# A graph layer on eight cores: order of the last two tiles, place of two jumps, rectified rows in PSUM

## The diff under test

There are three parts. TensorE works the last step like the others, all matmuls with `h_hi` first, and then those with `h_lo`, bank by bank. VectorE makes its jump after the last `h_lo` and before the first `g_lo`; ScalarE makes it right after it has issued its two loads, so that all its computing lies behind it. The rectified rows of the first three blocks are written to the PSUM banks 2, 3 and 4 instead of SBUF; only the general path copies them to SBUF, and it isn't entered here.

```diff
+        own["h2_acc"] = [psum[:, bank, :] for bank in (2, 3, C)]
...
+            for b in range(len(BLOCKS) - 1):
+                ins = nc.vector.tensor_copy(own["h2"][:, b, :], own["h2_acc"][b])
+            ins.then_inc(h2_kept, 1)
+            for engine in engines:
+                engine.wait_ge(h2_kept, 1)
...
+        h2_acc = own["h2_acc"]
...
+        def act_loads(act):
+            load_first_x(act, 1)
+            load_adj(0, act)
+
...
-            load_first_x(act, 1)
-            load_adj(0, act)
             act.wait_ge(constants, 1)
...
-                nc.scalar.activation(h2[:, b, :], x1[:, b, :], ACT.Relu, bias=nmr[:, T + b:T + b + 1],
+                nc.scalar.activation(h2_acc[b], x1[:, b, :], ACT.Relu, bias=nmr[:, T + b:T + b + 1],
...
+        def dve_rows(dve):
...
+            def add_rows(b):
+                dve.wait_ge(h2_made, b + 1)
+                nc.vector.tensor_tensor(rows_out[:, b, :], h2_acc[b], x1[:, b, :], ALU.add).then_inc(rows_made[b], 1)
...
             for c in range(C):
                 dve.wait_ge(g_hi_made, c + 1)
                 nc.vector.scalar_tensor_tensor(out=g_lo[:, c, :], in0=g_acc[c], scalar=G_SCALE / (ADJ_SCALE * H_SCALE),
                                                in1=g_hi[:, c, :], op0=ALU.mult,
                                                op1=ALU.subtract).then_inc(g_lo_made, 1)
-
-        def dve_rows(dve):
...
-            for s, (t, n) in enumerate(STEPS[:-1]):
+            for s, (t, n) in enumerate(STEPS):
                 pe.wait_ge(h_hi_made, s + 1)
                 pe.wait_ge(a_lo_made, s + 1)
                 for k in range(t, t + n):
                     for c in range(C):
                         times_high(k, c)
                 pe.wait_ge(h_lo_made, s + 1)
-                for k in range(t, t + n):
+                if s + 1 < len(STEPS):
+                    for k in range(t, t + n):
+                        for c in range(C):
+                            mm = times_low(k, c)
+                    mm.then_inc(tile_used, 1)
+                else:
                     for c in range(C):
-                        mm = times_low(k, c)
-                mm.then_inc(tile_used, 1)
-            t, n = STEPS[-1]
-            pe.wait_ge(a_lo_made, len(STEPS))
-            pe.wait_ge(h_lo_made, len(STEPS))
-            for c in range(C):
-                for k in range(t, t + n):
-                    times_high(k, c)
-                    mm = times_low(k, c)
-                mm.then_inc(g_done, 1)
+                        for k in range(t, t + n):
+                            mm = times_low(k, c)
+                        mm.then_inc(g_done, 1)
...
         sync_loads(nc.sync)
         pool_tiles(nc.gpsimd)
-        act_tiles(nc.scalar)
+        act_loads(nc.scalar)
         dve_tiles(nc.vector)
         pe_products(nc.tensor)
...
         def finish_rows():
             sync_stores(nc.sync)
             pool_rows(nc.gpsimd)
+            act_tiles(nc.scalar)
             act_rows(nc.scalar)
             dve_rows(nc.vector)
             pe_flag(nc.tensor)
```

More of the change, by code:

```diff
@@ L70, in gnn_kernel @@
         psum = ctx.enter_context(nc.psum_tensor("psum", [P, 8, BANK], F32))
+        own["h2_acc"] = [psum[:, bank, :] for bank in (2, 3, C)]
         stored = [ctx.enter_context(nc.semaphore(f"stored{b}")) for b in range(len(BLOCKS))]
         flag_made = ctx.enter_context(nc.semaphore("flag_made"))
+        h2_kept = ctx.enter_context(nc.semaphore("h2_kept"))
         engines = (nc.sync, nc.gpsimd, nc.scalar, nc.vector, nc.tensor)
@@ L416, in add_rows @@
                 dve.wait_ge(h2_made, b + 1)
-                nc.vector.tensor_tensor(rows_out[:, b, :], h2[:, b, :], x1[:, b, :], ALU.add).then_inc(rows_made[b], 1)
+                nc.vector.tensor_tensor(rows_out[:, b, :], h2_acc[b], x1[:, b, :], ALU.add).then_inc(rows_made[b], 1)
             def variance(b, n):
@@ L421, in variance @@
                 nc.vector.bn_aggr(mv[:, T + b, :], parts).then_inc(var_done, 1)
+            for c in range(C):
+                dve.wait_ge(g_hi_made, c + 1)
+                nc.vector.scalar_tensor_tensor(out=g_lo[:, c, :], in0=g_acc[c], scalar=G_SCALE / (ADJ_SCALE * H_SCALE),
+                                               in1=g_hi[:, c, :], op0=ALU.mult,
+                                               op1=ALU.subtract).then_inc(g_lo_made, 1)
             dve.wait_ge(bias_added, len(BLOCKS))
```

## What the kernel has to compute

```python
h = jnp.maximum(_layernorm(x, axis=-1), 0.0)          # x: 3327 x 512
x = x + (adj @ (h @ weight) + bias)                   # adj: 3327 x 3327, weight: 512 x 512
h = jnp.maximum(_layernorm(x, axis=-1), 0.0)
x = x + _L1_gnn_ref(h, adj, pairs, Wq, bq, Wk, bk)
```

## Where the time went without the edit

| | before |
|---|---|
| median of 3 executions | 88.41 us (87.86 to 88.61) |
| the profiled execution | 88.47 us |
| span from its first to its last instruction, slowest core | 87.0 us |
| spans of the 8 cores | 85.7 to 87.0 us |
| busy: TensorE, VectorE, ScalarE, GpSimd | 74.1, 60.8, 61.9, 43.7 us |
| TensorE's granted clock, 60 to 82 us | 1.00 |

### One profiled run, no edit

How to read it: one execution, slowest core, us unless ns; L and a number is a source line. 1 busy time by engine, 2 the same in 40 slices (tenths; PEclk the granted TensorE clock), 3 DMA queues, 4 the chain that set the end, 5 groups by cost and what they waited for, 6 DMA issues and landing times.

```text
span 87.0 us, 1544 instructions; the slowest of 8 cores (85.7 to 87.0 us)
## 1 busy us (share of the span) xinstructions
PE 74.1 (85%) x390; PEld 38.7 (44%) x390; DVE 60.8 (70%) x110; ACT 61.9 (71%) x88; POOL 43.7 (50%) x95
## 2 busy tenths in 40 slices
PE   1997464999999999999999999999969999999000
PEld 0332212455555555555555555555525544457000
DVE  2040895998999989999998998454550542858872
ACT  0601929979999999999999946999932426769600
POOL 1040077257255250759898888989980000261540
PEclk9999997599999999999999999999999999999955
DMA  0989999999999999999999300000000000003043
GB/s 0 204 128 253 275 297 322 293 356 323 324 301 337 318 331 350 318 335 354 314 331 186 63 0 0 0 0 4 4 4 0 0 8 11 4 0 121 7 148 131
DMA packets 5249, 14.70 MB, mean 169 GB/s; under 512 B 592, under 2 KB 1360, under 8 KB 5104
## 3 DMA queue, kind: packets, MB, share of 16 engines
q1 hardware_dynamic: 4944, 14.17, 52.4%
q10 hardware_dynamic: 288, 0.34, 2.2%
HBM read 13.66 MB, written 0.85 MB: 167 GB/s over the span
## 4 chain that ended last, share of the span: by engine, by line
ACT 32%; issue 21%; DVE 17%; POOL 11%; DMA 8%; PE 5%; ACTq 2%; DVEq 1%; POOLq 0%
ACT psum L291 13%; DMA adjT<-adjT_own 8%; ACT sign L282 8%; ACT a_hi L312 7%; DVE bn L350 5%; POOL rstd L237 5%; ACT h_hi L303 3%; DVE h_lo L372 3%; DVE x_own L408 3%; DVE bn L413 2%; DVE a_lo L363 2%; PE psum L455 2%; PE psum L459 2%; PE psum L456 2%; POOL w_lo L251 1%
## 5 line engine op out<-in xcount | busy, mean ns | idle before, releaser
L455 PE MATMUL psum<-a_hi,h_hi 128*128 128x416 f16 x104 | 36.1, 347 | 4.1 <-ACT h_hi L321 1.7
L456 PE MATMUL psum<-a_lo,h_hi 128*128 128x416 f16 x104 | 36.1, 347 | 0.0
L459 PE MATMUL psum<-a_hi,h_lo 128*128 128x416 f16 x104 | 22.2, 342 | 0.5 <-DVE h_lo L372 0.5
L291 ACT ACTIVATE psum<-x,nmr,rstd 128x512 f32<-128x512 f32 x26 | 19.3, 770 | 3.6 <-POOL nmr L240 3.6
L372 DVE TENSOR_TENSOR h_lo<-psum,h_hi 128x1024 f16<-128x1024 f32 (+1 forms) x15 | 16.2, 1083 | 5.8 <-ACT h_hi L303 5.4
L233 POOL TENSOR_SCALAR var_eps<-mv 128x2 f32<-128x2 f32 (+1 forms) x18 | 4.1, 228 | 32.0 <-DVE mv L356 18.7
L350 DVE BATCH_NORM_STATS2 bn<-x 128x6 f32<-128x512 f32 x26 | 16.7, 682 | 2.6 <-DMA x<-x_own 2.6
L363 DVE SCALAR_TENSOR_TENSOR a_lo<-adjT,a_hi 128x832 f16<-128x832 f32 (+1 forms) x15 | 14.4, 958 | 5.4 <-ACT a_hi L312 5.3
L455 PEld LDWEIGHTS psum<-a_hi,h_hi 128*128 128x128 f16 x104 | 10.3, 99 | 13.5 <-issue 5.9
L312 ACT ACTIVATE a_hi<-adjT 128x832 f16<-128x832 f32 (+1 forms) x15 | 11.9, 794 | 5.2 <-DMA adjT<-adjT_own 5.2
L459 PEld LDWEIGHTS psum<-a_hi,h_lo 128*128 128x128 f16 x104 | 10.3, 99 | 9.3 <-issue 1.6
(11 more groups left out here) (36 smaller groups left out, 48.0 us busy)
## 6 DMA issues: line engine op xcount, KB each, us to landing
x<-x_own SPq DMA_DIRECT2D x11, 512.0 KB, 17.9
adjT<-adjT_own SPq DMA_DIRECT2D x11, 416.0 KB, 18.3
w_raw<-w SPq DMA_DIRECT2D x1, 1024.0 KB, 20.0
x<-x_own SPq DMA_DIRECT2D x3, 256.0 KB, 7.0
out<-rows_out SPq DMA_DIRECT2D x3, 256.0 KB, 2.5
adjT<-adjT_own SPq DMA_DIRECT2D x3, 208.0 KB, 8.7
bias<-b SPq DMA_DIRECT2D x1, 256.0 KB, 18.2
adjT<-adjT_own ACTq DMA_DIRECT2D x1, 208.0 KB, 6.8
```

The lines of the kernel that those rows point to most:

```text
L291: nc.scalar.activation(h32[t % H_RING], x[:, t, :], ACT.Relu, bias=nmr[:, t:t + 1], scale=rstd[:, t:t + 1]).then_inc(h_made, 1)
L455: nc.tensor.matmul(g_acc[c], hi, a_hi[:, t % RING, :], start=(t == 0), stop=False)
L456: nc.tensor.matmul(g_acc[c], hi, a_lo[:, t % RING, :], start=False, stop=False)
L459: return nc.tensor.matmul(g_acc[c], h_lo[:, t % RING, c * P:(c + 1) * P], a_hi[:, t % RING, :], start=False, stop=(t == T - 1))
```

## Timing with the edit

Change in run time: -0.72%.

| | before | after |
|---|---|---|
| median of 16 executions each | 88.06 us (87.67 to 88.92) | 87.57 us (87.24 to 87.82) |
| ratio, 95% interval | | 0.9928 [0.9904, 0.9952] |
| the profiled execution | 88.47 us | 87.68 us |
| spans of the 8 cores | 85.7 to 87.0 us | 83.9 to 86.5 us |
| first a_hi starts, over the 8 cores | 5.68 to 8.35 us, mean 7.34 | 7.70 to 10.18 us, mean 8.80 |

The change makes the kernel faster by 0.7%, about 0.6 us by the ratio and 0.5 us by the medians, where 1.7 us were forecast. The time lies just inside the upper end of the range (87.6), but the size of the gain does not hold.

A forecast was written before the change was run, and what follows sets the result against it. The prediction took the end as set by TensorE's last tile step, its four products and VectorE, after a stretch hanging on ScalarE. Terms 1.0 + 0.7 = 1.7 us took 88.4 to 86.7 us, range 86.0 to 87.6.

The forecast's parts named there:

- a jump takes about 2.4 us: ScalarE's jump at the program's start: taken as about 2.4 us, leaving over 2 us of room.
- VectorE's jump: Tail: moved ahead of g_lo, it falls into VectorE's wait for g_hi; another 0.6 to 0.8 us gained, 0.7 in the sum.
- over 2 us of room: Start: ScalarE's jump fits before a_hi at 8.35 us, after 4.80 us of idling; a longer delay held unlikely.
- this stretch hangs on ScalarE and is not touched: The stretch before the last tile step: set by ScalarE, left unchanged by the change.
- its strongest rival: Start: code fetch plus table load last beyond 8.35 us; 2.5 us shift gives 89.2 us; slower by over 1%: 0.05.
- h_hi first in the last step: TensorE's last step: 16 h_hi matmuls fill the 0.97 us wait for h_lo; all 24 end about 1.0 us earlier.
- The forecast of 1.2 us: VectorE after the last product: add 0.4, spread 0.4, aggregate 0.2 and gaps, 1.2 us where it took 1.83.
- I give them nothing: PSUM copies of three blocks and ScalarE's jump: off the path that sets the end, counted as no gain.

## Looking back

### Why the prediction was wrong in size

The forecast was faster, 86.7 us; measured were 87.57 us, a gain of 0.7% and not of 2%. The direction and two of the terms were near right; one term was missing that took back most of the gain, and one gain was counted as nothing. That the time still fell inside the range of 86.0 to 87.6 us is luck: the kernel before measured 88.06 us in the sixteen executions, not the 88.4 that the forecast started from (the ratio on 88.4 gives 87.8 us), and the uncounted gain covered part of the missing loss. With the rectified rows back in SBUF the kernel took 88.23 us, no gain at all.

**The main cause: ScalarE's jump, moved to the start of the program, delays all computing.** The prediction said that a jump takes about 2.4 us, read from VectorE's jump in the tail, and that ScalarE has over 2 us of room before its first tile lands. That is the step that failed. The 2.4 us were those of a jump with the DMA engines nearly idle (share 0.04 from 70 to 74 us). At the start they are full (share 0.89 from 2 to 8.8 us), ScalarE's own two loads among the traffic, and the wait was 4.3 to 6.8 us over the eight cores; with the table load of 1.28 us behind it, the first a_hi started at up to 10.18 us instead of 8.35. In the steps nothing took that back: from the first a_hi to the last step's h_lo matmuls it was 58.56 us on the core that started at 7.70 us as on the one at 10.18. The prediction also said that this stretch hangs on ScalarE and is not touched; but TensorE was busy for all 38 us from 26 to 64 us, before and after, so a late start had no slack to vanish in. With ScalarE's jump alone put back behind g_hi the kernel took 85.97 us, 1.6 us less than the changed kernel, and the jump cost nothing there. Moved alone in the kernel before, it made it slower, 90.21 us beside 88.41. With the jump left at the start, but the first adj tile loaded by SyncE, the wait fell to 3.4 to 3.9 us and the kernel took 85.96 us. The prediction named this way as its strongest rival, with the right mechanism, but priced it as unlikely.

The Trainium skill bears on it ("Runtime: NRT & Kernel Launch", section "Instruction fetch mechanics"): a taken branch whose target lies outside the window of fetched code forces a DMA fetch before the engine can go on. The trace agrees: the stalls looked at have a packet of the instruction queue in them, and the one at the start, between 4.4 and 7.4 us over the eight cores, is missing from the kernel before. How long the stall is, the runs show: 1.8 to 2.4 us in the tail, 3.7 to 4.7 us in mid-run.

**h_hi first in the last step: right.** The prediction said 1.0 us, the wait of 0.97 us for h_lo. The stretch from the second to last step's h_lo matmuls to product 0's last matmuls went from 8.48 to 7.35 us, 1.1 us, and the wait is gone. No run moves this part alone. But the stretch is 7.35 to 7.38 us on every core of the six kernels with the new order, whatever else was put back in them, and 7.66 to 8.67 us in the two with the old one.

**VectorE's jump: right in kind, a little too high.** The prediction gave 0.7 us for VectorE following the products closely. The last variance came 1.37 us after the last product instead of 1.83, so 0.5 us; with this jump alone put back it was 1.89 us. The forecast of 1.2 us left 0.2 us for the gaps; the operations took 0.41, 0.43 and 0.21 us, and the gaps 0.32: the last add starts 0.11 us behind the product's end, and 0.11 and 0.10 us lie between the operations.

**Rectified rows in PSUM: the step "I give them nothing" failed.** They are worth about 0.6 us. After the last variance GpSimd makes var_eps and rstd, on which the last rows wait, and at that moment VectorE adds rows for blocks 1 and 2. When both operands of the adds lay in SBUF, those two instructions took 0.47 and 0.88 us; with one in PSUM, 0.19 and 0.55 us. The wait of VectorE for rstd, 0.52 us before, is gone. With the rows put back into SBUF alone, the slow pair came back and the kernel took 88.23 us, by the ratios 0.6 us more. The profile before showed it: the same GpSimd operations on one column took 0.19 and 0.55 or 0.56 us everywhere else in the tail. These are rows of that profile (start us, duration us), GpSimd's rstd before and at the end, and VectorE's wait for the last:

```profile
80.75 0.55 POOL L237 TENSOR_TENSOR rstd<-var_eps,minus_half 128x1 f32<-128x1 f32 x1
...
82.97 0.88 POOL L272 TENSOR_TENSOR rstd<-var_eps,minus_half 128x1 f32<-128x1 f32 x1
83.96 0.55 DVE L445 TENSOR_SCALAR h_own<-x_own,mv,rstd 128x512 f32<-128x512 f32 x1 [0.52 <-POOL rstd L272]
```

The slow ones began while such adds ran (82.10 to 83.44 us here); an rstd that began 0.21 us ahead of an add kept its 0.56 us. The Trainium skill states the rule ("SBUF — State Buffer", section "Who interferes with whom"): a VectorE instruction with two SBUF inputs contends with a GpSimd instruction that reads SBUF, and one with at most one such input, outside the two-port modes, doesn't. The trace agrees: 0.47 and 0.88 us beside adds with two operands in SBUF, 0.19 and 0.55 us beside adds with one.

The sum with the measured terms: 1.1 + 0.5 + 0.6 = 2.2 us of gain at the end of the program. With ScalarE's jump put back, and so without the late start, the ratio to the kernel before was 0.9746, which is 2.2 us of 88.4; with it, 1.6 us are given back and 0.6 remain.

### What to carry to other kernels

Price a jump at the place where it will stand, not where it stood: look at the DMA share there, at what the engine itself has just issued, and at the room behind it, on the core that is slowest. Here a jump was free in a wait for compute with quiet DMA engines, and costly right behind loads. A wait at the start that looks like slack (4.8 us for the first tile) is covered by the same DMA engines that have to bring the code, so the two do not overlap freely.

When a small operation on the chain takes longer at one place than at all others, look at what the neighbour engine reads at that moment; an operand moved to PSUM can speed up an engine whose own instructions the diff doesn't touch.

### What the runs showed of the hardware that was not expected

The wait behind a jump, from ScalarE's last work or issue to the table load: 1.8 to 2.4 us with quiet DMA engines, 3.7 to 4.7 us with full ones, 4.2 to 6.8 us with full ones and 336 KB of the engine's own loads just issued (four kernels, eight cores each), 3.4 to 3.9 us with 128 KB of them.

A stall of ScalarE in mid-run costs more than its length. With its jump behind its work of the fifth step, ScalarE stood 4.2 us, then 1.28 us for the table load, and the kernel took 94.26 us, 8.3 us over the one that jumps in the tail. TensorE was starved (busy 0.93 of 5 us from 27 to 32 us), and its granted clock then fell to a mean of 0.70, that is, it ran a part of the stretch at the lower of its two levels (1.2 and 2.4 GHz), as windows of that kernel's slowest core show (window us: length, then busy us (count) of TensorE, its weight loads, VectorE, ScalarE and GpSimd, granted clock, DMA share, GB/s):

```profile
21.00:27.00 6.00, 4.38 (x24) 2.28 (x24) 2.47 (x5) 1.79 (x3) 1.24 (x4) 1.00 0.99 333
27.00:32.00 5.00, 0.93 (x3) 0.44 (x4) 3.46 (x6) 4.90 (x8) 0.76 (x3) 0.79 1.03 341
32.00:40.00 8.00, 8.00 (x33) 3.88 (x32) 6.88 (x13) 7.82 (x12) 1.99 (x8) 0.70 1.00 338
```

Earlier in the program such a fall cost nothing on the core where it can be compared. In the changed kernel core 7 had a mean granted clock of 0.67 from 10 to 15 us, after TensorE had been busy for 1.93 of the 5 us before; again a part of the stretch at the lower level. Core 5 had no fall there, as its clock row (tenths in 40 slices) shows:

```profile
PEclk9999999999999999999999999999999999999997
```

Both took the same time from the first a_hi to the last step's h_lo matmuls: 68.23 - 9.66 = 58.57 us on core 5 and 58.56 us on core 7.
